# TensorE's sum matmuls behind other row additions, ScalarE's second evictions later, and a block's sums kept in two parts

## What was changed

It moves work within each engine's fixed order; it adds and removes none.

TensorE, in every pair: the seven groups of sums stood, in the even round, after the row for score 1 (first_four, second half), score 2 (first_totals), score 4 (first_totals) and score 6 (rest_four), and in the odd round after score 1 (rest_four), 2 (rest_totals) and 6 (first_four, first half). They now stand after score 1 (first_four, second half), 3 (first_totals), 5 (first_totals) and 7 (rest_four) of the even round and after 2 (rest_four), 4 (rest_totals) and 6 (first_four, first half) of the odd one. (Scores are counted from 0 within a round.)

ScalarE, in every pair: the keep of the second tile (L591, L592) stands behind the exponentials of scores 7 and 8 of the pair and no longer ahead of them.

At the start of a block the sums of the block before are marked full in two steps, and ScalarE copies bank NUM[0] after the first and DEN and NUM[1] after the second, ahead of the exponential of score 8 and no longer behind it.

```diff
@@ -598,11 +598,16 @@
                 two = ps[:, PLACE[h], 2 * v:2 * v + 2, :]
                 nc.scalar.activation(two, two, ACT.Exp, bias=shift[:, h:h + 1], scale=scales[h]).then_inc(p_ready, 1)
 
-            def keep_sums(ib):
-                act.wait_ge(sums_full, ib + 1)
+            def keep_near(ib):
+
+                act.wait_ge(sums_full, ib * 2 + 1)
                 act.wait_ge(sums_turned, ib * 3 + 3)
+                nc.scalar.activation(sums[:, 0, :], NUM[0][:, :], ACT.Copy)
+
+            def keep_rest(ib):
+
+                act.wait_ge(sums_full, ib * 2 + 2)
                 nc.scalar.activation(sums[:, 2, :], DEN[:, :], ACT.Copy)
-                nc.scalar.activation(sums[:, 0, :], NUM[0][:, :], ACT.Copy)
                 nc.scalar.activation(sums[:, 1, :], NUM[1][:, :], ACT.Copy).then_inc(sums_kept, 1)
 
             def no_exp(r, n):
@@ -617,20 +622,21 @@
                 if old:
                     exp(r, 1, 3, v)
                     exp(r, 4, 4, v)
-                if new:
-                    keep(r + 2, (2 * s + 2) % 4)
+                if before is not None:
+                    keep_near(before)
                 if first:
                     act.wait_ge(shift_ready, 1)
                 if old:
                     exp(r, 7, 5, v)
                 else:
                     act.sem_inc(p_ready, 3)
+                if before is not None:
+                    keep_rest(before)
                 if new:
                     exp(r, 8, 0, v)
+                    keep(r + 2, (2 * s + 2) % 4)
                 else:
                     no_exp(r, 3)
-                if before is not None:
-                    keep_sums(before)
                 if old:
                     exp(r, 10, 6, v)
                 else:
@@ -659,7 +665,8 @@
             keep(0, 0)
             over_blocks(act, block)
             round_pair(NT, 0, new=False)
-            keep_sums(NIB - 1)
+            keep_near(NIB - 1)
+            keep_rest(NIB - 1)
 
             def exact_tables(n):
                 act.wait_ge(exact_turned, n + 1)
...
@@ -1178,58 +1185,63 @@
 
                 this, one, two = s, (s - 1) % 4, (s - 2) % 4
                 now, past = (s + 1) % 2, s % 2
-                if pos == 0:
+                if pos == 1:
+                    first_four(1, one, two, past)
+                elif pos == 3:
                     first_totals(0, past)
-                elif pos == 2:
+                elif pos == 5:
                     first_totals(1, past).then_inc(first_summed, 2)
-                elif pos == 4:
+                elif pos == 7:
                     pe.wait_ge(p_ready, r * 4)
                     rest_four(0, one, two, past)
-                elif pos == 6:
+                elif pos == 10:
                     rest_four(1, one, two, past).then_inc(rest_summed, 2)
-                elif pos == 8:
+                elif pos == 12:
                     pe.wait_ge(paired, r + (PAIR0 - 2))
                     rest_totals(s % 2).then_inc(pairs_summed, 2)
-                elif pos == 12:
+                elif pos == 14:
                     pe.wait_ge(p_ready, r * 4 + 4)
                     first_four(0, this, one, now)
-                elif pos == 14:
-                    first_four(1, this, one, now)
+
+            def old_three(j, old, v):
+
...
 
-                if pos < 12:
+                if pos == 14:
+                    pe.wait_ge(p_ready, r * 4 + 3)
+                    old_three(0, (s - 1) % 4, (s + 1) % 2)
+                else:
                     sums_plain(r, s, pos)
-                    return
-                one, now, j = (s - 1) % 4, (s + 1) % 2, (pos - 12) // 2
-                if j == 0:
-                    pe.wait_ge(p_ready, r * 4 + 3)
-                for m in (1, 2, 3):
-                    num(m, one, j, now)
-                total(0, 1, ps[:, 1, 2 * now + j, :])
 
             def sums_second(r, s, pos, before=None):
 
                 one, two, past = (s - 1) % 4, (s - 2) % 4, s % 2
-                if pos in (4, 6) and before is not None:
-                    j = (pos - 4) // 2
-                    if j == 0:
-                        pe.wait_ge(p_ready, r * 4 - 1)
-                    num(4, two, j, past)
-                    num(7, two, j, past)
-                    total(1, 4, ps[:, 4, 2 * past + j, :])
-                    ins = total(2, 7, ps[:, 7, 2 * past + j, :])
...
-                    if j == 1:
-                        ins.then_inc(sums_full, 1)
-                elif pos == 0 and before is not None:
-                    for j in range(2):
-                        total(2 * j, 2, ps[:, 2, 2 * past + j, :])
-                        ins = total(2 * j + 1, 3, ps[:, 3, 2 * past + j, :])
-                    ins.then_inc(first_summed, 1)
-                elif pos == 2 and before is not None:
-                    pe.wait_ge(paired, r + (PAIR0 - 2))
-                    rest_totals(s % 2).then_inc(pairs_summed, 2)
-                elif pos == 12:
+                if before is not None:
+                    if pos == 1:
+                        old_three(1, two, past).then_inc(sums_full, 1)
+                    elif pos == 3:
+                        for j in range(2):
+                            total(2 * j, 2, ps[:, 2, 2 * past + j, :])
+                            ins = total(2 * j + 1, 3, ps[:, 3, 2 * past + j, :])
+                        ins.then_inc(first_summed, 1)
+                    elif pos in (5, 7):
+                        j = (pos - 5) // 2
+                        if j == 0:
+                            pe.wait_ge(p_ready, r * 4 - 1)
+                        else:
+                            pe.wait_ge(paired, r + (PAIR0 - 2))
+                            rest_totals(s % 2).then_inc(pairs_summed, 2)
+                        num(4, two, j, past)
+                        num(7, two, j, past)
+                        total(1, 4, ps[:, 4, 2 * past + j, :])
+                        ins = total(2, 7, ps[:, 7, 2 * past + j, :])
+                        if j == 1:
+                            ins.then_inc(sums_full, 1)
+                if pos == 12:
                     if before is not None:
                         pe.wait_ge(sums_kept, before + 1)
                     pe.wait_ge(p_ready, r * 4)
...
@@ -1263,7 +1274,6 @@
                 elif pos == 12:
                     pe.wait_ge(paired, r + (PAIR0 - 2))
                     rest_totals(s % 2, (5, 6)).then_inc(pairs_summed, 2)
-                    sums_plain(r, s, 12)
                 else:
                     sums_plain(r, s, pos)
...
@@ -1289,58 +1299,55 @@
                     next_row(r - 1, 6, i - 1, 3, of_one)
                 else:
                     no_row(r, 1)
-                late()
+                sums(1)
                 if of_two is not None:
                     next_row(r - 1, 7, i - 2, 6, of_two)
                 else:
                     no_row(r, 2)
-                b()
+                sums(2)
                 next_row(r, 0, i, 1, half)
+                sums(3)
                 if of_one is not None:
                     next_row(r, 1, i - 1, 4, of_one)
                 else:
                     no_row(r, 4)
-                c()
+                sums(4)
                 if of_two is not None:
                     next_row(r, 2, i - 2, 7, of_two)
                 else:
                     no_row(r, 5)
+                sums(5)
                 next_row(r, 3, i, 2, half)
-                d()
+                sums(6)
                 if of_one is not None:
                     next_row(r, 4, i - 1, 5, of_one)
                 else:
                     no_row(r, 7)
-
-            def no_sums():
+                sums(7)
+
+            def no_sums(n):
                 pass
 
-            def two_rounds(r, s, half, sums, late, of_one, of_two, finishing=None, steps=(None, None)):
-                one_round(r, 2 * s, half, of_one, of_two, late, lambda: sums(r, s, 0), lambda: sums(r, s, 2),
-                          lambda: sums(r, s, 4), finishing, steps[0])
-                one_round(r + 1, 2 * s + 1, half, half, of_two, lambda: sums(r, s, 6), lambda: sums(r, s, 8),
-                          lambda: sums(r, s, 10), lambda: sums(r, s, 12), finishing, steps[1])
+            def two_rounds(r, s, half, sums, of_one, of_two, finishing=None, steps=(None, None)):
+                one_round(r, 2 * s, half, of_one, of_two, lambda n: sums(r, s, n), finishing, steps[0])
+                one_round(r + 1, 2 * s + 1, half, half, of_two, lambda n: sums(r, s, 8 + n), finishing, steps[1])
...
             def block(ib, half, first=False):
                 r, past = ib * T, 1 - half
                 if first:
-                    one_round(r, 0, half, None, None, no_sums, no_sums, no_sums, no_sums, begin=True)
-                    one_round(r + 1, 1, half, half, None, no_sums, no_sums, no_sums, no_sums)
+                    one_round(r, 0, half, None, None, no_sums, begin=True)
```

(50 more changed lines are left out.)

## What the kernel has to compute

```
h = relu(layernorm(x))
hh = (h @ W.T).reshape(n, 8, 32)
s_src = einsum('nhd,hd->nh', hh, a_src);  s_dst = einsum('nhd,hd->nh', hh, a_dst)
attn = s_src[:, None, :] + s_dst[None, :, :] + adj[:, :, None] * We[:, 0] + be
attn = where(adj > 0, attn, -inf)
attn = softmax(leaky_relu(attn, 0.2), axis=1)
out = x + einsum('ijh,jhd->ihd', attn, hh).reshape(n, 256) + h @ Wr.T + br
```

## The kernel as it stood

| what | value |
|---|---|
| time, median of 3 (lowest to highest) | 6221.02 us (6218.83 to 6223.46) |
| profiled execution: its time, its span | 6219.56 us, 6217.8 us |
| PE busy | 5879.3 us, 95% |
| DVE busy | 5666.5 us, 91% |
| ACT busy | 5476.4 us, 88% |
| POOL busy | 5446.9 us, 88% |
| DVE score (L875), 8192 times | 5543.1 us busy, 443.9 idle before, most of it on PE's row addition |
| ACT exponential (L599), 4096 times | 4425.6 us busy |
| PE row addition (L1126), 32768 matmuls | 2703.4 us busy |

### Profiler output for the unedited kernel

One profiled execution on the slowest core, in us unless ns is written; L12 is line 12 of the kernel. 1 busy time (PEld: TensorE's weight loads), 2 busy tenths in 40 slices (PEclk: granted clock), 3 DMA queues, 4 the chain that ended last, 5 costly groups with the idle time before them and its releaser, 6 DMA issues. The chain is left out here.

```text
span 6217.8 us, 183078 instructions
## 1 busy us (share of the span) xinstructions
PE 5879.3 (95%) x66463; PEld 2155.4 (35%) x66463; DVE 5666.5 (91%) x8681; ACT 5476.4 (88%) x6404; POOL 5446.9 (88%) x1183
## 2 busy tenths in 40 slices
PE   8899999999999999999999999999999999999998
PEld 6333333333333333333333333333333333333332
DVE  5899999989999899998999999998999989999997
ACT  5798998989989898998989889898998989989897
POOL 4698998989899898998989889898998989989897
PEclk9999999999999999999999999999999999999999
DMA  5222222222222222222222222222222222222221
GB/s 176 72 73 74 69 78 72 68 78 67 79 72 74 71 70 75 74 79 66 72 73 74 72 73 72 73 73 71 74 80 66 72 73 72 80 68 70 80 72 54
DMA packets 337408, 466.44 MB, mean 75 GB/s; under 512 B 30848, under 2 KB 204032, under 8 KB 337152
## 3 DMA queue, kind: packets, MB, share of 16 engines
q1 hardware_dynamic: 337152, 463.03, 25.5%
HBM read 436.22 MB, written 26.74 MB: 74 GB/s over the span
## 5 line engine op out<-in xcount | busy, mean ns | idle before, releaser
L875 DVE SCALAR_TENSOR_TENSOR ps<-bank,table,work 128x512 f32<-128x512 f32 x8192 | 5543.1, 743 | 443.9 <-PE bank L1126 346.8
L599 ACT ACTIVATE ps<-ps,shift 128x1024 f32<-128x1024 f32 x4096 | 4425.6, 1145 | 203.9 <-DVE ps L875 203.7
L1126 PE MATMUL bank<-drow,sel 128*32 128x512 bf16 x32768 | 2703.4, 382 | 268.4 <-DVE ps L875 230.4
L481 POOL TENSOR_TENSOR work<-ps 128x2048 f32<-128x2048 f32 (+1 forms) x512 | 2350.6, 4591 | 606.1 <-ACT ps L599 586.1
L1138 PE MATMUL bank<-ps,table 128*32 128x512 f32 x16384 | 2164.1, 594 | 21.3 <-ACT sums L606 20.8
L433 POOL TENSOR_SCALAR pen<-raw 128x2048 f32<-128x2048 f32 x257 | 1821.9, 7089 | 30.9 <-DMA raw<-in_adj_dram 9.1
L1126 PEld LDWEIGHTS bank<-drow,sel 128*32 128x32 bf16 x32768 | 873.0, 96 | 2781.2 <-DVE ps L875 1496.8
L437 POOL TENSOR_TENSOR raw<-raw,pen 128x2048 f32<-128x2048 f32 x257 | 1182.4, 4601 | 0.0
L1143 PE MATMUL bank<-ps,unit_col 128*8 128x512 f32 x8320 | 1139.6, 593 | 0.2 <-PEq L1273 0.2
L591 ACT ACTIVATE work<-bank 128x512 f32<-128x512 f32 x1025 | 604.1, 589 | 424.3 <-PE bank L1113 421.6
L1113 PE MATMUL bank<-eye,raw 128*128 128x128 f32 x4100 | 677.2, 288 | 0.0
(11 more groups left out here) (115 smaller groups left out, 506.3 us busy)
## 6 DMA issues: line engine op xcount, KB each, us to landing
raw<-in_adj_dram SPq DMA_DIRECT2D x257, 1024.0 KB, 5.3
table<-table_dram SPq DMA_DIRECT2D x512, 272.0 KB
ps<-in_x_dram SPq DMA_DIRECT2D x8, 1024.0 KB, 11.8
table_dram<-resid SPq DMA_DIRECT2D x64, 128.0 KB, 1.8
resid_dram<-result SPq DMA_DIRECT2D x64, 128.0 KB, 1.8
sel<-col_dram SPq DMA_DIRECT2D x512, 12.0 KB
resid<-resid_dram SPq DMA_DIRECT2D x16, 512.0 KB, 5.0
out_dram<-result SPq DMA_DIRECT2D x16, 512.0 KB, 4.0
```

Source lines behind the costliest of these rows:

```text
L481: gp.tensor_tensor(dsum[:, s % 2, lo - 4:hi - 4, :], ps[:, lo:hi, 2 * v, :], ps[:, lo:hi, 2 * v + 1, :], ALU.add).then_inc(paired, 2)
L599: nc.scalar.activation(two, two, ACT.Exp, bias=shift[:, h:h + 1], scale=scales[h]).then_inc(p_ready, 1)
L875: v.scalar_tensor_tensor(ps[:, PLACE[h], 2 * v_half + at % 2, :], V[at % 4][:, :], table[:, at // 2, at % 2, C + h:C + h + 1], tbl[:, at % ...
L1126: ins = mm(V[at % 4][cols, :], sel[:, at // 2, at % 2, h, cols], drow[:, half, :], start=False, stop=False, skip_group_check=True)
```

## Forecast, written ahead of the run

A loop through TensorE and VectorE, neither full, was taken to set the pace. 512 pairs x 0.55 = 280 us plus some 10 at block starts led to 5935 us, range 5890 to 6040.

## On the chip

Run time went down by 5.7%.

The kernel takes 5868.51 us (median of 4, 5867.39 to 5871.70) where the one before takes 6221.37 us (median of 4, 6218.83 to 6223.46): a ratio of 0.9433, 95% interval 0.9421 to 0.9444, 353 us faster. The granted clock is 0.993 in both profiled executions, so the clock has no part in this.

What follows compares the result with a forecast made beforehand.

Steps and rivals of the forecast that it cites:

- the spacing: TensorE, sums one row apart: the next row's delay adds up; with two or three rows between, both VectorE gaps should close.
- the size of a pair: Plain pair of rounds: falls from 11.47 to between 10.8 and 11.1 us, likeliest 10.92; 512 pairs x 0.55 = 280 us.
- the block starts: TensorE waited 25.3 us in all for the kept sums; the copy in two parts should give back some 10.
- ScalarE's later keep merely comes in time: ScalarE in every pair: the later keep still comes in time, and its exponentials come earlier; no gain was sized.
- The prediction's own bound of 10.8 us a pair: Fast end of the expected pair time, 10.8 to 11.1 us, with TensorE at 10.7 and VectorE at 10.9 us.
- The way it named to a slower kernel: ScalarE waits for score 7, keeps the tile about 1 us too late for TensorE; about 6270 us; slower had chance 0.05.

## Looking back

### Why the prediction was right in kind and short in size

The main cause of the 353 us: between any two of TensorE's seven groups of sums, 0.86 us each, now stand two or three row additions, where several stood one apart, and ScalarE delivers the exponentials that one of the groups waits for before it keeps a tile. Together these bring the rows that VectorE waited for in time, all but 0.3 us a pair, and a pair of rounds falls from 11.47 to 10.86 us, 512 times, 314 us. Neither part does it alone: TensorE's order without the keep's new place (but with a block's sums copied earlier) gave 6073.34 us, the keep's new place without TensorE's order 6227.25 us, where before is 6221.14 us on that chip. Some 37 us more fall mostly at block starts. The prediction had the spacing right; the steps that failed are two terms of its sum, the size of a pair and the block starts.

- **That the spacing of the groups sets the gaps: right, and shown.** The prediction said that both of VectorE's gaps follow two groups that stand one row apart. With one group of the seven put back a row earlier, so that this happens once a pair, the kernel took 5967.68 us and one gap came back in each pair, 0.32 us long (0.25 in the same round before the change). The arithmetic behind it: a row has two scores' time, 1.34 us, to be ready, and two rows with one group cost TensorE 1.30 us. Two groups around a single row cost 2 x 0.86 + 0.22 = 1.9 us, and the row behind them is late.

- **That ScalarE's later keep merely comes in time: too little.** The prediction treated it as a risk and gave it no part of the gain. With the keep put back in the new kernel, a chain of 3.24 us (from the end of the turned tile over two copies and two exponentials) ends 0.29 us after TensorE reaches the group that needs them, a pair takes 11.19 us and the kernel 6073.34 us. Before the change that chain was hidden: TensorE came to this group 3.56 us after the turned tile, and with the keep moved alone the time stayed. This did not move the predicted number, because the real change had both, but the reason given for it was half of the reason.

- **The size of a pair: the term mis-sized first.** The prediction took 10.92 us, a gain of 0.55, since it saw two engines with 10.7 and 10.9 us of work of their own and little room between them. Measured are 10.86 and a gain of 0.61, 0.06 us x 512 = 31 us more. TensorE's own work is 10.8 us (a tile turned behind a row costs 0.1 more than was read), and it runs without a gap. VectorE's is not 10.90 but 16 x 0.66 = 10.6: a stretch of 8 scores in 5.36 us, the last of them 0.74 long, has seven steps of 0.66. Adding up the two stretches counted the last score of each in full, and a score that came 0.17 us late in the longer one as work. Where TensorE left a group out, the same 16 scores took 10.65. So there was room of some 0.3 us, and the pair takes what the fuller engine, TensorE, needs.

- **The block starts: the term mis-sized second.** The prediction counted the one wait that the list of waits names, 25.3 us of TensorE for the copied sums, and expected 10 of it back. Measured are about 37 us. With the sums copied in one piece again 24 us were lost, near the whole wait of 25.3. The other 13 us are no part of that wait, and their cause is open. At one block's start VectorE stands still for 4.5 us before and 1.9 after; that difference of 2.6 also holds the gaps that plain pairs lose.

- **The range was cut too tight on the fast side.** The prediction's own bound of 10.8 us a pair gives 512 x 0.67 = 343 us, 5878 us even without block starts, and yet the range ended at 5890. The measured 5868.51 us lies 21 us below it. Of the 66 us between 5935 and 5868.5, the pair accounts for 31 and the block starts for 27; the rest is rounding, as the prediction's own sum gives 5931.

- **The way it named to a slower kernel, ScalarE's new order holding TensorE up: it did not happen.** ScalarE's busy time is 93% of the span and it still waits 298.1 us for scores.

The Trainium skill, Perfetto Trace Analysis, Identifying the Most-Contended Engine, says that the busy share of matmuls is a poor measure of how near TensorE is to its limit, since pipelined instructions look smaller in the trace. In this case the share happened to fit: the starts give 10.86 of 11.47 us a pair, 95%, and the page shows 95% before and 98% after. The Trainium skill, Perfetto Trace Analysis, Optimization Strategy, takes a gap that keeps repeating on an engine as a possible sign of too few buffers. Here the runs differ: the gaps of 0.32 and 0.25 us went with the same buffers and another order of instructions.

### What to carry to other kernels

Where an engine executes in fixed order and serves both a short loop (here a row that the next score needs) and bulk work with slack, spread the bulk work so that between two pieces there is enough of the loop's work for its consumer: what counts is the time between two deliveries, not the sum. When the spacing of one engine is changed, follow every wait of the moved pieces, since the producer that was just in time before becomes the next limit: TensorE's order (with the copies' new places) was worth 148 us and the keep's new place nothing, each without the other, and 353 us together. To price such a change, take the starts of both nearly full engines in order, with the costs of each kind of transition, and not the lengths of their busy stretches; and price a rare phase by its whole length against that of the plain one, not by a single named wait.

### What the runs showed beyond that

The busy time of the same 8192 scores fell from 5543.1 to 5494.0 us, and to 5450.3 with a group left out, although one score has a mean of 743 to 744 ns in all three. Neighbouring scores overlap when their rows are early and then start 0.66 us apart; a row that is up to 0.08 us late only shortens the overlap, and the engine shows as busy all the same. So the busy time of these scores is no exact measure of VectorE's own work; part of it is short waits.

One cost stands in both kernels. Six times, at the end of every second block, a pair takes 5 to 7 us longer, since rows come late from TensorE for a reason that the profile does not name (its list of waits has the row addition behind "issue" 6 times, 23.1 us in all before the change and 19.9 after). The change leaves that as it was.
